# Row statistics on VectorE for every third group's sums of squares in a graph network kernel

## The edit

In stages 2 and 3, groups whose number leaves 2 when divided by 3 (in stage 2 and in the later part of stage 3 these are the edge groups) no longer get squaring activations on ScalarE. VectorE takes their `bn_stats` (row mean, and the sum of squared deviations, of two pairs of rows), forms 128 x mean^2, adds the deviations, and bounds the result as before. The other groups keep the squares. The condition under which a slot is squared, `S.kind(n) in ALL`, becomes `S.kind(n) is not None` with the remainder; the order of VectorE's list in a round changes in part.

```diff
+        zn6 = sb("zn6", [P, 2, J // 2, 6])
+        square = sb("square", [P, 2, 2, J])
...
+            def by_stats(n):
+                return S.kind(n) is not None and n % 3 == 2
+            def by_squares(n):
+                return S.kind(n) is not None and n % 3 != 2
+            def count(n, which):
+                return sum(which(m) for m in range(n + 1))
...  (ScalarE)
                         n = at.i - 2
-                        if S.kind(n) in ALL:
+                        if by_squares(n):
                             at.wait(act, z_ready, lambda i: up(i - 2))
-                            at.wait(act, ssq_ready, lambda i: J * up(i - 3))
+                            at.wait(act, ssq_ready, lambda i: J * count(i - 3, by_squares))
                             at.wait(act, var_ready, lambda i: rounds2(i - 1))
                             for j in range(J):
                                 nc.scalar.activation(junk[:, j, :], ..., ACT.Square,
...  (VectorE)
-                        if at.i >= 3:
-                            if S.kind(at.i - 3) in ALL:
-                                at.wait(dve, ssq_ready, lambda i: J * up(i - 3))
-                                V.tensor_scalar(var[:, par, 0:4], ssq[:, (at.i - 3) % 2, :], ...).then_inc(var_ready, 1)
-                            else:
-                                at.idle(dve).then_inc(var_ready, 1)
+                        m = at.i - 3
+                        if by_squares(m):
+                            at.wait(dve, ssq_ready, lambda i: J * count(i - 3, by_squares))
+                            V.tensor_scalar(var[:, par, 0:4], ssq[:, m % 2, :], ...).then_inc(var_ready, 1)
+                        elif by_stats(m):
+                            at.wait(dve, z_stats, lambda i: count(i - 3, by_stats))
+                            row_mean = bn_part(m % 2, 1, zn6)
+                            V.scalar_tensor_tensor(out=square[:, m % 2, 0], in0=row_mean, scalar=float(F), in1=row_mean,
+                                                   op0=ALU.mult, op1=ALU.mult).then_inc(mean_squared, 1)
                         n = at.i - 4
...                      (scaling of group i-4, as before)
+                        if by_stats(m):
+                            at.wait(dve, mean_squared, lambda i: count(i - 3, by_stats))
+                            V.tensor_tensor(square[:, m % 2, 1], square[:, m % 2, 0], bn_part(m % 2, 2, zn6),
+                                            ALU.add).then_inc(squares_summed, 1)
+                        n = at.i - 5
+                        if S.kind(n) in FULL:
+                            at.wait(dve, sum_done, lambda i: up(i - 5, *FULL))
+                            at.wait(dve, nmean_done, lambda i: rounds2(i - 1))
+                            V.bn_stats(bn6[:, n % 2, 0, :], row_pair(v, 0))
+                        if at.i >= 3 and not by_squares(m):
+                            if by_stats(m):
+                                at.wait(dve, squares_summed, lambda i: count(i - 3, by_stats))
+                                V.tensor_scalar(var[:, par, 0:4], square[:, m % 2, 1], ...).then_inc(var_ready, 1)
+                            else:
+                                at.idle(dve).then_inc(var_ready, 1)
+                        if by_stats(at.i - 2):
+                            at.wait(dve, z_ready, lambda i: up(i - 2))
+                            z_new = bank[2 + (at.i - 2) % 6][:, :].rearrange("p (j f) -> p j f", j=J)
+                            V.bn_stats(zn6[:, at.i % 2, 0, :], row_pair(z_new, 0))
                         if at.i >= 3:
                             at.wait(dve, std_ready, rounds2)
                             V.reciprocal(inv[:, par, 0:8], std[:, par, 0:8]).then_inc(inv_ready, 1)
-                        n = at.i - 5
-                        if S.kind(n) in FULL:
-                            at.wait(dve, sum_done, lambda i: up(i - 5, *FULL))
-                            V.bn_stats(bn6[:, n % 2, 0, :], row_pair(v, 0))
+                        if by_stats(at.i - 2):
+                            V.bn_stats(zn6[:, at.i % 2, 1, :], row_pair(z_new, 1)).then_inc(z_stats, 1)
```

More of the change, by code:

```diff
@@ L251, in ln_part, with bn_part @@
             return ln_raw[:, par].rearrange("p l a (b c) -> p l (a b) c", c=3)[:, :, :, part]
-        def bn_part(slot, part):
-            return bn6[:, slot].rearrange("p a (b c) -> p (a b) c", c=3)[:, :, part]
+        def bn_part(slot, part, of=bn6):
+            return of[:, slot].rearrange("p a (b c) -> p (a b) c", c=3)[:, :, part]
         nmean = sb("nmean", [P, 2, J])
@@ L886, in sage_phase @@
             rowsT_done, ssq_ready, std_ready = sem(f"{name}_rT"), sem(f"{name}_ssq"), sem(f"{name}_std")
+            z_stats = sem(f"{name}_z_stats")
+            mean_squared, squares_summed = sem(f"{name}_mean_squared"), sem(f"{name}_squares_summed")
             var_ready, nmean_done, sums_done, mean_done = sem(f"{name}_var"), sem(f"{name}_nmean"), sem(f"{name}_agg"), sem(f"{name}_mean")
@@ L1055, in body @@
                         par = at.i % 2
-                        if at.i >= 3:
-                            if S.kind(at.i - 3) in ALL:
-                                at.wait(dve, ssq_ready, lambda i: J * up(i - 3))
-                                V.tensor_scalar(var[:, par, 0:4], ssq[:, (at.i - 3) % 2, :], NORM_EPS * NORM_EPS, None,
-                                                ALU.max).then_inc(var_ready, 1)
-                            else:
-                                at.idle(dve).then_inc(var_ready, 1)
+                        m = at.i - 3
+                        if by_squares(m):
+                            at.wait(dve, ssq_ready, lambda i: J * count(i - 3, by_squares))
+                            V.tensor_scalar(var[:, par, 0:4], ssq[:, m % 2, :], NORM_EPS * NORM_EPS, None, ALU.max).then_inc(var_ready, 1)
+                        elif by_stats(m):
[3 more added lines that the diff above has]
+                                                   op0=ALU.mult, op1=ALU.mult).then_inc(mean_squared, 1)
                         n = at.i - 4
@@ L1071, in body @@
                                                    in1=over_row(inv[:, 1 - par, 0:J]), op0=ALU.max, op1=ALU.mult).then_inc(u_done, 1)
+                        if by_stats(m):
[6 more added lines that the diff above has]
+                            at.wait(dve, nmean_done, lambda i: rounds2(i - 1))
+                            v = bank[2 + n % 6][:, :].rearrange("p (j f) -> p j f", j=J)
+                            V.bn_stats(bn6[:, n % 2, 0, :], row_pair(v, 0))
+                        if at.i >= 3 and not by_squares(m):
+                            if by_stats(m):
+                                at.wait(dve, squares_summed, lambda i: count(i - 3, by_stats))
+                                V.tensor_scalar(var[:, par, 0:4], square[:, m % 2, 1], NORM_EPS * NORM_EPS, None,
+                                                ALU.max).then_inc(var_ready, 1)
+                            else:
[4 more added lines that the diff above has]
+                            V.bn_stats(zn6[:, at.i % 2, 0, :], row_pair(z_new, 0))
                         if at.i >= 3:
@@ L1074, in body @@
                             V.reciprocal(inv[:, par, 0:8], std[:, par, 0:8]).then_inc(inv_ready, 1)
-                        n = at.i - 5
-                        if S.kind(n) in FULL:
-                            at.wait(dve, sum_done, lambda i: up(i - 5, *FULL))
-                            v = bank[2 + n % 6][:, :].rearrange("p (j f) -> p j f", j=J)
-                            V.bn_stats(bn6[:, n % 2, 0, :], row_pair(v, 0))
+                        if by_stats(at.i - 2):
+                            V.bn_stats(zn6[:, at.i % 2, 1, :], row_pair(z_new, 1)).then_inc(z_stats, 1)
                         if at.i >= 3:
```

## What the kernel has to compute

```python
def sage_conv(x, src, dst, num_nodes, W_l, b_l, W_r):
    msg = x[src]
    agg = jax.ops.segment_sum(msg, dst, num_segments=num_nodes)
    cnt = jax.ops.segment_sum(jnp.ones((src.shape[0],), x.dtype), dst, num_segments=num_nodes)
    mean = agg / jnp.maximum(cnt, 1.0)[:, None]
    out = mean @ W_l.T + b_l + x @ W_r.T
    norm = jnp.linalg.norm(out, axis=-1, keepdims=True)
    return out / jnp.maximum(norm, EPS)
...
h = relu(sage_conv(x, src, dst, N, W_l0, b_l0, W_r0))
h = relu(sage_conv(h, src, dst, N, W_l1, b_l1, W_r1))
x = layernorm(x + h)
```

## Baseline

| | us | note |
|---|---|---|
| median of 3 runs | 1513.22 | 1512.76 to 1514.96 |
| profiled execution, its own time | 1516.82 | |
| its span | 1514.7 | mean granted clock 0.947 |
| TensorE matmuls busy | 1230.6 | 81% |
| VectorE busy | 1036.9 | 68% |
| ScalarE busy | 1091.4 | 72% |
| GpSimd busy | 834.4 | 55% |

### Profiler output for the unedited kernel

The page is one execution under the profiler, slowest core; times in us unless marked ns, Lnnn a source line. Parts: engine busy times, 40 slices in busy tenths (PEclk is TensorE's granted clock), DMA queues, the critical chain, the costliest instruction groups (busy, mean ns, idle before and its releaser), DMA issues. The chain is left out here.

```text
span 1514.7 us, 37179 instructions
## 1 busy us (share of the span) xinstructions
PE 1230.6 (81%) x9235; PEld 1107.8 (73%) x9260; DVE 1036.9 (68%) x3100; ACT 1091.4 (72%) x4266; POOL 834.4 (55%) x842
## 2 busy tenths in 40 slices
PE   1799999999999999999996789989587776454552
PEld 0699999999999999999995667777455554344441
DVE  3688888888888898778785477777355563444442
ACT  0367777777777789999998599999699993333332
POOL 2277777777777665565564655543377703333333
PEclk9999999999999999999999799999799997878786
DMA  4344434444344333434433799998699962323230
GB/s 112 103 131 133 136 135 135 135 138 131 126 138 138 118 127 126 146 127 143 136 118 114 227 290 295 289 289 288 205 291 297 296 206 77 102 88 101 93 98 28
DMA packets 142051, 242.61 MB, mean 160 GB/s; under 512 B 29766, under 2 KB 31816, under 8 KB 141846
## 3 DMA queue, kind: packets, MB, share of 16 engines
q1 hardware_dynamic: 129173, 216.85, 43.4%
q0 software_dynamic: 12800, 24.85, 6.4%
HBM read 146.47 MB, written 96.54 MB: 160 GB/s over the span
## 5 line engine op out<-in xcount | busy, mean ns | idle before, releaser
L857 POOL TENSOR_TENSOR x<-v,ln_raw 128x512 f32<-128x512 f32 x123 | 128.9, 1048 | 201.3 <-DVE inv L766 199.9
L1035 ACT ACTIVATE junk<-bank 128x128 f32<-128x128 f32 x592 | 179.9, 443 | 69.7 <-PE bank L1004 69.7
L1145 POOL DMA_INDIRECT out_dram<-results,out_idx x100 | 98.5, 985 | 196.8 <-ACT results L1045 121.9
L1001 PE MATMUL bank<-wbuf,x1T 128*128 128x128 f32 x1184 | 202.6, 297 | 0.0
L999 PE MATMUL bank<-bias_rows,ones 96*128 96x512 bf16 x148 | 61.5, 416 | 164.8 <-ACT results L1045 115.0
L1001 PEld LDWEIGHTS bank<-wbuf,x1T 128*128 128x128 f32 x1184 | 190.3, 213 | 6.5 <-issue 0.3
L733 DVE BATCH_NORM_STATS2 ln_raw<-results 128x6 f32<-128x256 f32 x492 | 182.4, 418 | 3.7 <-ACT results L687 3.7
L1045 ACT ACTIVATE x<-bank,nmean,inv 128x128 f32<-128x128 f32 x392 | 173.8, 734 | 2.5 <-DVE nmean L1083 2.5
L865 POOL TENSOR_TENSOR xb<-xg,bias 128x512 f32<-128x512 f32 x123 | 159.5, 1297 | 7.9 <-PE bank L602 7.9
L1035 ACT ACTIVATION_READ_ACCUMULATOR junk<-bank 128x1 f32 x592 | 158.3, 374 | 0.0
L782 DVE SCALAR_TENSOR_TENSOR v<-bank,inv,xb 128x128 f32<-128x128 f32 x492 | 137.9, 343 | 28.3 <-PE bank L609 27.8
(11 more groups left out here) (162 smaller groups left out, 3491.2 us busy)
## 6 DMA issues: line engine op xcount, KB each, us to landing
x_table<-x SPq DMA_DIRECT2D x122, 256.0 KB, 2.1
h_table<-results SPq DMA_DIRECT2D x122, 256.0 KB, 2.1
rows<-h_table SPq DMA_DIRECT2D x122, 256.0 KB
xg<-x_table SPq DMA_DIRECT2D x122, 256.0 KB, 3.4
xg<-in_x_dram SPq DMA_DIRECT2D x97, 256.0 KB, 2.7
out_dram<-x SPq DMA_DIRECT2D x97, 256.0 KB, 3.9
inv_count<-inv_line SPq DMA_DIRECT2D x50, 256.0 KB, 4.1
rows<-x_table SPq DMA_DIRECT2D x25, 256.0 KB
```

Of the source, the lines that this page charges most:

```text
L857: Q.tensor_tensor(x1[:, n % 3], v3[:, n % 2], on_rows(ln_part(1 - at.i % 2, 1)[:, 2]), ALU.subtract).then_inc(x1_centred, 1)
L1001: mm = pe.matmul(zb[:, j * F:(j + 1) * F], x1T[:, n % 2, j * F:(j + 1) * F], wr_e if edge else wr1, start=False, stop=j == J - 1 and not edge)
L1035: nc.scalar.activation(junk[:, j, :], bank[2 + n % 6][:, j * F:(j + 1) * F], ACT.Square, accum_out=ssq[:, n % 2, j:j + 1]).then_inc(ssq_re ...
```

## On the chip

The edit cost 5.8% of the run time.

The changed kernel takes 1602.08 us (median of 4 runs, 1600.60 to 1602.96) against 1513.15 us: a ratio of 1.0584, 95% interval 1.0566 to 1.0603, so 89 us slower. Its profiled execution took 1602.42 us, with a span of 1600.4 us against 1514.7 us; the spans are 85.7 us apart and not 89, since the profiled execution before was itself almost 4 us above its median.

What follows compares the result with a forecast made beforehand. ScalarE was taken to bound the dense part, a serial chain the sparse part. The sum was 1513 - 27 (dense gain) + 55 (sparse loss) = 1541 us, with 1522 to 1566 us in 8 of 10 cases.

Steps and rivals of the forecast that it cites:

- The dense part was to give 27 us: 25 triples of stage 2, about 15 of stage 3: ScalarE relieved of 1.12 us each, at most 45 us, taken as 27.
- The DMA engines, which the forecast let cap the gain: Dense part: DMA engines busy 0.89 to 0.91 of the time, leaving about a tenth of some 375 us.
- VectorE gets fuller: Dense part: VectorE, busy 148 of 200 us, takes added work in the same round trip; no separate time given.
- The sparse part was to lose 2.4 us a triple, 55 us in all: Last 23 triples, two empty slots and one edge group: new work lies on one serial chain, costing 55 us.
- Empty slots' squares: Sparse part: empty slots now get squares; one set falls between the copy and the normalising, 1.1 us a triple.
- Two more row statistics ahead of the scan: Sparse part's chain, on VectorE: two added row statistics before the scan, 0.86 us a triple.
- Two small operations: Sparse part's chain: two dependent operations ahead of the variance, about 0.2 us each with the handover, 0.4 us a triple.
- The removed squares of the sparse part: Sparse part: the squares taken off ScalarE lay beside the serial chain, so removing them gives nothing.
- The way to a faster kernel: Dense part gives 45 us, empty slots' squares find a gap, 30 us comes back: near 1498 us; faster by over 0.2%: 0.10.

## Afterwards

### Why the prediction was wrong

The direction was right, and so was the place of most of the loss; the time of 1541 us and its range of 1522 to 1566 us were not: the kernel takes 1602 us. The measured main cause: in the sparse part (the last 23 triples, of two empty slots and an edge group) the serial chain grew from 10.65 to 13.66 us a triple, and the time from its start to the end by 72 of the 86 us by which the span grew. Of these 3.01 us, 1.00 us is TensorE's lower clock, 0.87 us the squares of an empty slot, 0.74 us the two row statistics and 0.37 us the small operations. The other 13 us were lost in the dense part (stage 2 and the 45 node groups at the start of stage 3), where a gain had been forecast: stage 2 lost about 19 us and the node part gained about 6.

**The dense part was to give 27 us, because ScalarE, busy 93% and more, bounds it.** This is the step that failed by most: 13.3 us were lost, 40 us away. Two things were wrong in it, the gain and the price.

- The relief alone is worth little. With every third group's squares left out of the kernel before and nothing in their place the whole kernel was 13 us faster (ratio 0.9919); stage 2 went from 8.97 to 8.80 us a triple, though about 1.0 us of ScalarE's work had gone (four squares were put at 1.12 us, but they begin 0.25 us apart). In the edge's round VectorE's scan and product, 2.4 us, stand ahead of the bound that ScalarE waits for. The kernel before showed that wait with 0.39 us of idle; with the squares gone it was 1.36 us. The busy share of 93% was read as a bound, and the wait that ends last in the round that was to be relieved was not looked up. No run moved that bound ahead of the scan, so this reading rests on the trace. The DMA engines, which the forecast let cap the gain, are not seen to hold stage 2: their share was 0.93 before and 0.95 with the squares gone (870 to 1040 us), but only one engine's wait there, of 0.2 us, ended with a transfer. In the node part, where no scan stands, the same relief gave 0.64 us of its 1.0.
- The price was left out of the sum. "VectorE gets fuller" was said and given no time of its own. From 8.80 us, the new work and its order took stage 2 to 9.73 us a triple. With the sum and the bound of the squares moved ahead of the scaling and of the row statistics of another group, it fell to 9.20 us and the kernel to 1585.9 us: this part of the order cost 0.53 us a triple in stage 2 and 0.25 us in the node part, which then took 8.96 us, as with the squares gone for nothing. The remaining 0.40 us of stage 2 is not taken apart by a run; what remains are the row statistics, the small operations ahead of the bound, and a row statistic that was moved ahead of the reciprocal. Moving the row statistics to a node's place, in VectorE's changed order, made stage 2 worse, 10.10 us, so the edge's place was not what made them dear.

**The sparse part was to lose 2.4 us a triple, 55 us in all.** The chain and its three terms held; a fourth term was missing, and the loss was 72 us.

- Empty slots' squares, forecast 1.1 us: 0.87 us. Taken out of the changed kernel they gave 25.8 us back; added alone to the kernel before they cost 29.5 us. Both are more than 0.87 us x 23 = 20 us, since TensorE's stretch, from its first matmul of the edge group to the row statistics, moved with them, by 0.57 and 0.44 us a triple. When they were taken out, 0.30 us a triple went back to the new order of VectorE's list: without squares, the go-ahead for an empty slot's root comes behind a row statistic.
- Two more row statistics ahead of the scan, forecast 0.86 us: 0.74 us. Two small operations, forecast 0.4 us: 0.37 us. These three terms sum to 1.98 us and were each a little too high.
- TensorE's stretch was not in the sum, and grew by 1.00 us, from 4.73 to 5.73 us, the largest single term. No work was added there. TensorE idled 7.1 us ahead of it instead of 5.1 us, and the granted clock of the sparse part fell from 0.79 to 0.62. With filler matmuls in the changed kernel's idle time the granted clock over a stretch was 1.00 and not 0.50, the stretch 3.07 us, and the kernel took 1549.1 us instead of 1602.1. The Trainium skill, in "TensorE: Matmul & The Clock Gate", section "HAM oscillation — how this bites in real kernels", tells of the like: waits, there for DMA, between groups of matmuls let the clock fall, so that each next group starts at half rate. The trace agrees, 5.73 against 3.07 us, and the two levels are 1.2 and 2.4 GHz.

**The removed squares of the sparse part were to give nothing there.** This held: with them left out of the kernel before the triple took 10.67 us, against 10.65.

**The way to a faster kernel was a dense part that gives its full 45 us, with a gap in the chain for the empty slots' squares.** Both halves were closed: with the squares left out for nothing, the kernel was 14.5 us ahead where the sparse part begins, even with no price at all, and the empty slots' squares found no gap.

### What to carry to other kernels

An engine that is busy nine tenths of the time need not be a bound to be paid off by the microsecond: look up, in the round from which work is taken, which wait ends last, and how much idle time it already has. Work moved to an engine that runs its list in order costs its place as well as its length; a result that another engine waits for goes ahead of work that nobody waits for. A change of order acts in every round, also in those from which no work was taken. In a serial chain, count TensorE's stretch at the clock that it will have after the longer idle time, and look at every new condition for what it does with empty slots.

### What the runs showed of the hardware

TensorE's clock changes in the middle of a stretch of matmuls. In the changed kernel with empty slots left without squares, after 6.5 us of idle, the timeline of TensorE's pairs reads:

```profile
1431.77 0.63 PE L1015 MATMUL bank<-wbuf,x1T 128*128 128x128 f32 x2
...
1432.19 0.63 PE L1018 MATMUL bank<-wbuf,r 128*128 128x128 f32 x2
...
1433.41 0.39 PE L1015 MATMUL bank<-wbuf,x1T 128*128 128x128 f32 x2
1433.63 0.39 PE L1018 MATMUL bank<-wbuf,r 128*128 128x128 f32 x2
```

Pairs begin 0.42 to 0.43 us apart at the lower level (granted clock 0.50, 1430.6 to 1433.0 us), and 0.22 us apart at the higher one (1.00, from 1433.4 us). In that kernel the whole stretch took 4.4, 5.3 and 5.7 us in turn, from triple to triple, with the same work. In the kernel before it crept from 5.75 down to 4.34 us over seven or eight triples and began again; in the changed kernel, with a triple 3 us longer, it was 5.71 to 5.75 us every time. So the average of such a part says little about one triple.
